# Cutting a sorted edge list into six chunks instead of five in a two-layer graph kernel

## The diff under test

```diff
-CHUNKS = [240] * 5
+CHUNKS = [80] + [224] * 5
...
-MIX = 20
+MIX = 16
...
-        WORDS = 46176
+        WORDS = 45624
```

## The computation

```python
h = emb; acc = emb                                # N = 12501 rows of 128
for _ in range(2):
    h = segment_sum(adj_val[:, None] * h[adj_col], adj_row, num_segments=N)
    acc = acc + h
graph_item_embs = acc / 3
combined = graph_item_embs[items] + item_features[items]
...                                               # session gate, 1024 sessions x 50 places
scores = select @ l2norm(graph_item_embs).T       # 1024 x 12501
```

## Baseline

| | before |
|---|---|
| time, median of 3 | 4502.19 us (4496.03 to 4506.94) |
| profiled execution | 4506.33 us, span 4504.6 us |
| granted clock, share of full | 0.873 |
| PE busy | 3181.8 us (71%) |
| DVE busy | 3388.3 us (75%) |
| ACT busy | 1531.3 us (34%) |
| POOL busy | 2863.3 us (64%) |
| first quad begins | about 333 us |
| store of the first layer's rows begins | 2204.56 us |
| second layer's quads | about 2230 to 3760 us |

### One profiled run, no edit

One profiled execution on the slowest core, in us unless ns is written; L12 is line 12 of the kernel. 1 busy time (PEld: TensorE's weight loads), 2 busy tenths in 40 slices (PEclk: granted clock), 3 DMA queues, 4 the chain that ended last, 5 costly groups with the idle time before them and its releaser, 6 DMA issues.

```text
span 4504.6 us, 83222 instructions
## 1 busy us (share of the span) xinstructions
PE 3181.8 (71%) x20531; PEld 2726.9 (61%) x20532; DVE 3388.3 (75%) x10501; ACT 1531.3 (34%) x4534; POOL 2863.3 (64%) x2829
## 2 busy tenths in 40 slices
PE   4959967994998499765455655655656655688888
PEld 3849956883887489655445555555656554354444
DVE  7979987998898799875766776866857757365665
ACT  3949915870884299100000000000000003354543
POOL 2465774678277637777377767677777772776640
PEclk9979988997999799887777887877978878798889
DMA  0001110111011101141331111111111112489983
GB/s 9 0 27 37 50 56 16 39 50 44 17 50 51 33 23 50 52 115 53 88 101 53 53 47 53 47 52 53 53 52 53 53 52 75 52 104 125 130 122 148
DMA packets 150467, 263.10 MB, mean 58 GB/s; under 512 B 48559, under 2 KB 101086, under 8 KB 145086
## 3 DMA queue, kind: packets, MB, share of 16 engines
q0 software_dynamic: 88000, 180.40, 20.4%
q1 hardware_dynamic: 62206, 79.56, 5.0%
HBM read 195.73 MB, written 64.05 MB: 58 GB/s over the span
## 4 chain that ended last, share of the span: by engine, by line
DVE 26%; PE 20%; POOL 20%; issue 19%; DMA 8%; DVEq 6%; ACT 0%; ACTq 0%; SPq 0%; POOLq 0%
POOL arena L516 15%; PE ps_app L1055 10%; DVE arena L723 9%; DMA scores<-arena 5%; DVE arena L691 5%; POOL arena L532 4%; PE ps_val L1018 3%; DVE arena L583 3%; PE ps_rank L993 2%; DVE arena L648 2%; DVEq L691 2%; PE ps_idx L1015 2%; DVEq L697 2%; DVE arena L653 1%; PE ps_app L1097 1%
## 5 line engine op out<-in xcount | busy, mean ns | idle before, releaser
L1055 PE MATMUL ps_app<-arena 128*128 x11520 | 1709.5, 311 | 879.8 <-DVE arena L691 300.0
L1055 PEld LDWEIGHTS ps_app<-arena 128*128 128x128 f32 x11520 | 1588.2, 221 | 994.1 <-issue 991.5
L516 POOL DMA_INDIRECT arena<-in_emb,arena x1175 | 1271.7, 1082 | 643.3 <-issue 347.4
L723 DVE TENSOR_TENSOR arena<-arena,ps_app 128x256 f32 x2880 | 1184.1, 411 | 575.1 <-PE ps_app L1055 545.2
L516 POOL DMA_INDIRECT arena<-h_rows,arena x1175 | 1116.7, 950 | 450.1 <-issue 344.4
L691 DVE TENSOR_SCALAR arena<-iota_r,arena 128x256 f32<-128x256 f32 x2880 | 1191.8, 415 | 117.7 <-issue 109.2
L1198 ACT ACTIVATE arena<-arena 125x128 bf16<-125x128 bf16 x3360 | 1071.9, 570 | 110.0 <-DVE arena L646 109.3
L1222 ACT ACTIVATE arena<-arena 128x128 f32 x70 | 20.6, 295 | 1954.9 <-ACTq L1215 1953.6
L1018 PE MATMUL ps_val<-arena 125*128 125x288 bf16 x3600 | 641.5, 287 | 0.0
L532 POOL DMA_INDIRECT arena<-combined_rows,idx x400 | 388.3, 971 | 245.5 <-issue 116.4
L1015 PE MATMUL ps_idx<-arena 125*128 125x288 bf16 x2400 | 496.3, 288 | 29.0 <-ACT arena L1198 27.6
(11 more groups left out here) (181 smaller groups left out, 2367.0 us busy)
## 6 DMA issues: line engine op xcount, KB each, us to landing
scores<-arena SPq DMA_DIRECT2D x32, 1280.0 KB, 22.8
arena<-in_emb,arena POOLq DMA_INDIRECT x1175, 2.5
arena<-h_rows,arena POOLq DMA_INDIRECT x1175, 2.5
scores<-arena SPq DMA_DIRECT2D x8, 1130.5 KB, 21.0
arena<-combined_rows,idx POOLq DMA_INDIRECT x400, 14.8
h_rows<-arena SPq DMA_DIRECT2D x1, 6272.0 KB, 23.6
combined_rows<-arena SPq DMA_DIRECT2D x7, 896.0 KB, 8.6
arena<-in_emb SPq DMA_DIRECT2D x6, 896.0 KB
```

The lines of the kernel that those rows point to most:

```text
L516: pool.indirect_dma_start(out=gath[:, at:at + D], out_offset=None, in_=table[:, :], in_offset=bass.IndirectOffsetOnAxis(ap=idx_s[:, TG0[k] ...
L723: ins = dve.tensor_tensor(part, part, ps_app[n][:, u, :], ALU.add)
L1055: ins = pe.matmul(ps_app[b][:, u, r * P:r * P + P], hot[:, b, u, r * P:r * P + P], gath[:, bass.ds(offs[u], D)], start=True, stop=True)
```

## Measured

The kernel now needs 2.9% more time.

The changed kernel takes 4634.82 us (median of 4, 4628.17 to 4637.07) against 4504.56 us: ratio 1.029, 95% interval 1.0271 to 1.0309, so 130 us slower. First the head of its page: span, and busy time, share and instructions of each engine.

What follows compares the result with a forecast made beforehand. Leftover units were taken as bound by ScalarE, quads alone by gathers. First layer 199 + 340 + 3 x 381 + 258 + 328 = 2268 us against 2200, 68 lost; second layer about 10 more: 4580 us, range 4530 to 4630.

Steps and rivals of the forecast that it cites:

- the main mechanism: First layer: leftover units run with no quads between them, at twelve ScalarE planes of 0.319 us, 3.8 us a unit.
- A later stage: First layer, stages after chunk 0's: 381 us each against 413 before, with rounds of 78 us against 82.
- The start: Head of the first layer: chunk 0's 40 fewer units and smaller ranking bring the first quad near 199 us instead of 333.
- The first stage: Chunk 0's stage: round 79, leftovers 145, finish 6, twelve quads 35, ranking with four quads 75, in all 340 us.
- 258 + 328: First layer's last stage, kept at 258 us, plus its gather-bound end, falling from 371 to about 328 us.
- the quads alone: Later stage, quads after the rounds and finish: fall to 47 us since gathers get ahead.
- The second layer: Second layer, gather-paced at 1.3 us a tile: twelve more quads and one more chunk turn cost about 10 us.
- The other side: Leftover units at TensorE's pace, about 2.3 us, save 87 us: 4493 us; chance of faster 0.08.

## Afterwards

### Why the prediction was wrong

The forecast was 4580 us with a range of 4530 to 4630 and a chance of 0.88 for slower; the kernel takes 4634.82 us. The direction held, and so did the main mechanism, units left over at ScalarE's pace. A later stage was forecast too short, in part because gathers were supposed to get ahead in a pause, which they hardly do.

The main cause of the slowdown is the units left over. A unit is four columns of edges, permuted with twelve small ScalarE instructions (planes); a quad applies four tiles, whose rows GpSimd gathers into a ring of buffers; a stage is the time in which one chunk is applied in quads while the next one's units are made. The old 60 units a chunk fitted three rounds of 20 without rest; the new 56 make three rounds of 16 and 8 over, and in the first stage one round and 40 over. The units over run with no quads beside them at ScalarE's 3.65 us a unit. These pauses add 245 us to the first layer, more than the shorter start (138 us) gives back. The shrunken round alone, with five chunks, costs 100 us; six chunks that leave hardly a unit over cost 47 us, against 130 us for the change; and moving a third of ScalarE's work in those stretches to VectorE won 63 us back.

Step by step:

- **The start.** Forecast: first quad near 199 us instead of 333. It begins at 194.5 us, against 332.5 before: 138 us saved where 134 were forecast. Right, as a sum. Within it the ranking's float32 sums on TensorE, of which part was to go, did not shrink: the chain has 20.80 us for them at 80 columns and 20.12 at 240, while the scan on VectorE fell from 24.67 to 8.34 us.

```profile
30.51 8.34 DVE arena L583
40.74 5.23 PE ps_rank L978 x49
46.48 20.80 PE ps_rank L993 x98
```

- **The first stage.** Forecast 340 us, of it 145 for about 38 units at 3.8 us, 6 for their finish and 35 for the twelve quads behind. Measured 340.3 us, first quad to first quad; the pause, with its finish, is 146.9 us at a pace of 3.65 us, and the twelve quads take 40.0. The total is right, but its closeness is luck: 4 us too many for the pause and 5 too few for the quads cancel.
- **A later stage: the step that failed.** Forecast 381 us against 413 before. Measured 397.4 to 398.7 us, so 17 us more in each of three stages, and 17 us more from the fifth stage's first quad to the layer's end (603.5 us against 258 + 328): 69 us, of which the start gave 4 back. That is the first layer's miss of 65 us (2332.9 against 2268). On the forecast's boundaries, which lie 10 us ahead of a first quad's end, chunk 2's stage shows where: rounds 238 us instead of 234 (64 gathers at the forecast's own 1.25 us make 80 us a round, not its 78); pause with finish 30 instead of 24; quads alone 54 instead of 47; the ranking 76, as forecast.
- Of these, the pause held six units, not five: the trace has 72 planes in one run of 22.18 us behind the last quad.

```profile
1169.33 22.18 ACT L1198 ACTIVATE arena<-arena 125x128 bf16<-125x128 bf16 x72 [1.97 <-DVE arena L646]
```

- The term that failed in its mechanism is the quads alone, put at 47 us for 16 quads (77 for 20 before) since gathers were to get ahead in the pause; at the old pace 16 are 62. The ring lets them run only four quads ahead of the last one finished: with 48 quads done, 208 gathers are issued at the end of chunk 2's pause, and in the kernel before 206 to 208 were at the same point. So the pause makes up what the shorter rounds left behind (197 gathers at their end against 201 to 203), and gives no more. GpSimd, in chunk 2's stage:

```profile
1182.73 0.94 POOL L516 DMA_INDIRECT arena<-in_emb,arena  x1 [0.30 <-issue]
1202.39 0.94 POOL L516 DMA_INDIRECT arena<-in_emb,arena  x1 [18.71 <-PE ps_app L1055]
```

It sat idle 18.71 us of a 30 us pause. With 12 leftovers a stage and five chunks it was 31.89 us of 45, and the same 20 quads behind took 73 to 74 us in a stage, against 74 to 75 before. Those quads go at the pace of the gathers (41 in the 54 us of chunk 2's stage, 60 in 77 us before, 1.3 us each), so a pause ahead of them is hardly paid back.

- **The second layer.** Forecast 10 us more for 12 more quads and one more chunk; measured 7. Right. What follows the second layer's quads took 4.5 us less, which was not in the forecast.
- **The other side** named, leftovers at TensorE's pace of 2.3 us, did not happen: TensorE waited 45.2 of the first pause's 147 us for ScalarE. With eight planes a unit instead of twelve in those stretches the pace went to 2.42 us, which is near what that side supposed, and the kernel was still 67 us slower than before.

A plane's price can also be estimated ahead. The Trainium skill, "ScalarE: Activation LUTs", section "What ACT_TABLE_LOAD costs", gives an ACTIVATE with one pointer operand 280 ns and 0.833 ns an element, with about 93 ns of overlap back to back; for 128 elements that is an estimate of 294 ns, and this trace has 22.18 us / 72 = 308 ns. By that, a unit's twelve planes would be 3.5 us; the measured 3.65 to 3.70 us decides. The agreement is in the spacing alone: one plane is recorded here at 563 ns and overlaps the next by some 258 ns, where the same figures would give an estimate of 387 ns and 93 ns.

### What to carry to other kernels

When work of two kinds is interleaved in rounds, look at what is left over before looking at the round: with five chunks and only the round shrunk from 20 units to 16, rounds that became 14 us a stage shorter cost 39 us of leftovers in the same stage. A leftover is priced by the engine that is fullest when it runs alone, here ScalarE with a 35% share of the whole span. In this kernel the pauses cost 245 us where the earlier start gave 138 back; six chunk sizes that the round nearly divides were some 84 us better than the changed kernel, and putting the leftovers between quads some 50 us. A pause of one engine is only made up later if the buffers between the engines are deep enough to be filled in it; look for a wait such as the 18.71 us for which a gather waited for TensorE in a 30 us pause.

### What the hardware showed that was not expected

- A ScalarE plane is recorded at 0.56 us, but in a run without a break the next one starts 0.31 us after it. So twelve planes behind a wait for VectorE took 3.96 us, while 120 without a break took 36.77 us, or 3.68 us for twelve.
- The float32 sums of the ranking, 49 products in 98 matmul instructions, each product behind one pick of ScalarE, took 20.80 us at 80 columns and 18.62 to 18.81 us at 224. Their length on the chain did not follow the columns; what fixes it (the picks, the waits or the weight loads) was not tried.
- Six even chunks (five of 208 columns and one of 160) made the second layer's quads 23 us longer and the change's 80 and five of 224 only 7 us, with 372 quads in both. The traces show the difference as waits of GpSimd's gathers: their idle time in the second layer is 384 us before, 392 with the change and 405 with the even chunks, and of it 40, 53 and 59 us are waits for TensorE's quads. Why the even chunks have more of them was not tried.
